# Convolution chain: unpadded even/odd-row images, 128-pixel tiles, basis convolutions as sixteen 32x32 tiles, strip transfers on two queues

## The edit

HI and LO become two planes each, one of even and one of odd rows, without padding columns, so that a tile of 128 pixels (one row of each of two steps of two) holds real pixels alone: 32 tiles, eight strips of four. The columns that a shifted strip wraps around are zeroed in the strips afterwards: by VectorE for the first strip, by ScalarE for the others. For the first strip, VectorE also makes the LS copy. The transfers of a strip are issued from two queues, SyncE's and ScalarE's, and the third stack TS takes four transfers a batch where it took three. The 1x1 and the 3x3 basis convolutions, before 16 and 48 recorded passes on the full array, are done on 32x32 tiles of it, batch by row quarter. ScalarE's copy of the sums falls away, VectorE adds to X from PSUM. Filling matmuls on X are put in ahead of and between the basis convolutions. The main parts:

```diff
-NT = H * PW // P
-STRIP_T = 5
-SL = STRIP_T * P
-S0 = SL + 2 * PW
+NT = PIX // P
+STRIP_T = 4
+SL = CR * W
+S0 = (CR // 2 + 1) * W
 TIT = 2 * STRIP_T
 STEPS = NT // TIT
-REST = NT - STEPS * TIT
-NDMA = 21
+NHI = 12
+NREST = 25
+NFIX = 6
+QP = 9
+PL = (H + 2) // 2 * W
...
-        HI = sb("HI", [P, PH * PW], F32R)[0]
-        LO = sb("LO", [P, PH * PW], F32R)[0]
-        P1 = sb("P1", [P, PH * PW])[0]
-        HS = [sb(f"HS{i}", [P, B, S0], F32R)[0] for i in range(2)]
-        LS = [sb(f"LS{i}", [P, B, S0], F32R)[0] for i in range(2)]
-        TS = [sb("TS0", [96, B, SL], F32R, at=img_at)[0], sb("TS1", [96, B, SL], F32R, at=u_at)[0]]
+        HI = sb("HI", [P, 2, PL + 2], F32R)[0]
+        LO = sb("LO", [P, 2, PL + 2], F32R)[0]
+        HS = [sb(f"HS{i}", [P, B, 2, S0], F32R)[0] for i in range(2)]
+        LS = [sb(f"LS{i}", [P, B, 2, S0], F32R)[0] for i in range(2)]
+        TS = [sb("TS0", [96, B, 2, SL // 2], F32R, at=img_at)[0], sb("TS1", [96, B, 2, SL // 2], F32R)[0]]
...
+        def plane_rows(m, k, t):
+            a = 1 + (k * CR // 2 + 1 - t) * W
+            return m[:, t, a:a + CR // 2 * W].rearrange("p (r c) -> p r c", c=W)
+        def chunk_rows(k, t):
+            return U[:, k * CH:(k + 1) * CH].rearrange("p (r t c) -> p r t c", t=2, c=W)[:, :, 1 - t, :]
+        def stack_hi(queue, s, half, batches):
+            for b in batches:
+                for g in range(3):
+                    m = S0 - g // 2
+                    queue.dma_start(HS[half][32 * g:32 * g + 32, b, :, 0:m].bitcast(F32),
+                                    HI[32 * b:32 * b + 32, :, bass.ds(s * (SL // 2) + g, m)].bitcast(F32)).then_inc(strip_hi[half], 16)
+        def stack_lo(queue, s, half):
+            for b in range(B):
+                for g, stack in enumerate((HS, LS)):
+                    queue.dma_start(stack[half][96:128, b, :, :].bitcast(F32),
+                                    LO[32 * b:32 * b + 32, :, bass.ds(s * (SL // 2) + g, S0)].bitcast(F32)).then_inc(strip_rest[half], 16)
+        def stack_third(queue, s, half, batches):
+            m = SL // 2 - 1
+            for b in batches:
+                for dy in (0, 2):
+                    queue.dma_start(TS[half][32 * dy:32 * dy + 32, b, :, 0:m].bitcast(F32),
+                                    LO[32 * b:32 * b + 32, :, bass.ds(s * (SL // 2) + dy // 2 * W + 2, m)].bitcast(F32)).then_inc(strip_rest[half], 16)
+                for h in range(2):
+                    queue.dma_start(TS[half][32:64, b, h, 0:m].bitcast(F32),
+                                    LO[32 * b:32 * b + 32, 1 - h, bass.ds(s * (SL // 2) + h * W + 2, m)].bitcast(F32)).then_inc(strip_rest[half], 16)
+        def wrapped(m, p, c):
+            return m[p, :, :, :].rearrange("p b t (r c) -> p (b t r) c", c=W)[:, :, c:c + 1]
...
+            def repeat_hi(half, count):
+                sp.wait_ge(strip_hi[half], 16 * NHI * count)
+                sp.dma_start(LS[half][0:96, :, :, :].bitcast(F32), HS[half][0:96, :, :, :].bitcast(F32)).then_inc(strip_rest[half], 16)
+            sp.wait_ge(hi_done, 3)
+            stack_hi(sp, 0, 0, (0, 1))
+            sp.wait_ge(lo_done, 3)
+            stack_third(sp, 0, 0, range(B))
+            sp.wait_ge(hi_done, 5)
+            stack_hi(sp, 1, 1, range(B))
+            repeat_hi(1, 1)
+            sp.wait_ge(lo_done, 5)
+            stack_third(sp, 1, 1, (2, 3))
...
-                    s = 2 * it + half
                     sp.wait_ge(tile_done, (2 * it + half - 1) * B * STRIP_T)
-                    stack_hi(s, half, SL)
-                    stack_lo(s, half, SL)
-                    stack_third(s, half, SL)
-                    repeat_hi(half, SL, it + 1)
-            sp.wait_ge(tile_done, (2 * STEPS - 1) * B * STRIP_T)
-            stack_hi(2 * STEPS, 0, REST * P)
-            stack_lo(2 * STEPS, 0, REST * P)
-            stack_third(2 * STEPS, 0, REST * P)
-            repeat_hi(0, REST * P, STEPS + 1)
...
+            gp.wait_ge(norm0_done, NCH)
+            def lo(n):
+                k, t = n // 2, 1 - n % 2
+                gp.wait_ge(hi_done, n + 1)
+                gp.tensor_tensor(plane_rows(LO, k, t), chunk_rows(k, t), plane_rows(HI, k, t).bitcast(F32), ALU.subtract).then_inc(lo_done, 1)
+            for n_lo in range(3):
+                lo(n_lo)
+            gp.wait_ge(lo_done, 3)
+            gp.wait_ge(w0_split, 1)
+            gp.tensor_copy(WB[96:128, :, :], WA[32:64, :, :]).then_inc(w0_moved, 1)
+            gp.wait_ge(w0_moved, 1)
+            for dy in range(3):
+                gp.tensor_copy(WC[32 * dy:32 * dy + 32, :], WA[64:96, dy, :]).then_inc(w0_moved, 1)
+                gp.wait_ge(w0_moved, dy + 2)
+            for n_lo in range(3, 2 * NCH):
+                lo(n_lo)
...
+            act.activation(SROW[:, 0:1], MHALF[:, 0:1], ACT.Relu)
+            for n in range(3):
+                hi(n)
+            act.wait_ge(hi_done, 3)
+            stack_hi(act, 0, 0, (2, 3))
             act.wait_ge(w_par, 16)
-            for k in range(NCH):
-                act.wait_ge(pw_conv_done, k + 1)
-                act.activation(rows(P1[0:64, :], 1 + k * CR, CR), pw_bank(k)[0:64, :].rearrange("p (r c) -> p r c", c=W), ACT.Relu,
-                               bias=PAR[0:64, PB:PB + 1]).then_inc(p1_lower_done, 1)
-                if k + 2 < NCH:
-                    hi(k + 2)
-            for q in range(4):
-                act.wait_ge(para_conv_done, q + 1)
-                act.activation(para_rows(q, 0), ps[4 + q % 2][0:64, :].rearrange("p (r c) -> p r c", c=W), ACT.Identity,
-                               bias=PAR[0:64, CB:CB + 1]).then_inc(para_even_done, 1)
-            with act.Fori(0, STEPS) as it:
-                for pair in range(STRIP_T):
-                    act.wait_ge(sums_transposed, it * TIT + 2 * pair + 2)
-                    act.activation(P1[:, bass.ds(it * 2 * SL + pair * 2 * P, 2 * P)], pair_bank(pair), ACT.Copy).then_inc(block0_in_sbuf, 1)
-            for pair in range(2):
-                g = STEPS * TIT + 2 * pair
-                n = min(2, NT - g)
-                act.wait_ge(sums_transposed, g + n)
-                act.activation(P1[:, g * P:(g + n) * P], pair_bank(pair)[:, 0:n * P], ACT.Copy).then_inc(block0_in_sbuf, 1)
+            act.wait_ge(rstd_ready, 1)
+            act.wait_ge(pw_edge_done, 1)
+            for b in range(2):
+                act.activation(pq_rows(b, 0, 8), pq_bank(b), ACT.Relu, bias=PAR[:, PB:PB + 1]).then_inc(pq_by_scalar, 1)
+            for b in range(2):
+                act.activation(pq_rows(b, 8, 1), pq_edge_bank(b), ACT.Relu, bias=PB8[:, 0:1]).then_inc(pq_by_scalar, 1)
+            act.wait_ge(pq_by_scalar, 2)
+            for b in range(2):
+                act.activation(PQ[0:E0, b, 1:1 + W], PQ[0:E0, b, 1:1 + W], ACT.Copy, scale=0.0).then_inc(pq_by_scalar, 1)
+            act.wait_ge(lo_done, 3)
+            stack_lo(act, 0, 0)
+            for j in (0, 2):
+                act.wait_ge(para_conv_done, j + 1)
+                act.activation(PO[:, j * CH:(j + 1) * CH], ps[j][:, :], ACT.Identity, bias=PAR[:, CB:CB + 1]).then_inc(para_by_scalar, 1)
+            for j in (1, 3):
+                act.wait_ge(pt_done, j + 1)
+                act.activation(PT[:, 4 * j:4 * j + 4, :, :, :].rearrange("p u b h e -> p (u b h e)"), ps[4 + j][:, :], ACT.Copy).then_inc(pt_by_scalar, 1)
+            for n in range(3, 2 * NCH):
+                hi(n)
+            def fix(half, count, rest):
+                act.wait_ge(strip_hi[half], 16 * NHI * count)
+                act.wait_ge(strip_rest[half], rest)
+                for m, p, c in ((HS, slice(0, 32), 0), (HS, slice(64, 96), W - 1), (HS, slice(96, 128), 0),
+                                (LS, slice(0, 32), 0), (LS, slice(64, 96), W - 1), (TS, slice(0, 96), W - 1)):
+                    act.activation(wrapped(m[half], p, c), wrapped(m[half], p, c).bitcast(F32), ACT.Copy, scale=0.0).then_inc(strip_fixed[half], 1)
+            act.wait_ge(lo_done, 5)
+            stack_lo(act, 1, 1)
+            stack_third(act, 1, 1, (0, 1))
+            fix(1, 1, 16 * NREST)
+            act.wait_ge(lo_done, 2 * NCH)
+            with act.Fori(1, STEPS) as it:
+                for half in range(2):
+                    act.wait_ge(tile_done, (2 * it + half - 1) * B * STRIP_T)
+                    stack_lo(act, 2 * it + half, half)
+                    stack_third(act, 2 * it + half, half, (0, 1))
+                    fix(half, it + 1, 16 * NREST * it + (16 * (NREST - 1) if half == 0 else 16 * NREST))
...
+            def fill_x(n):
+                for _ in range(n):
+                    pe.matmul(ps[7][:, W:W + 256], X[:, 0:P], X[:, 0:256], start=True, stop=True)
+            pe.wait_ge(x_in[0], 16)
+            fill_x(12)
             pe.wait_ge(w_pw, 64)
-            for k in range(NCH):
-                pe.wait_ge(norm0_done, k + 1)
-                if k >= 4:
-                    pe.wait_ge(p1_lower_done, k - 3)
```

(190 more changed lines are left out.)

121 lines of the change are left out of this document (57 added, 64 removed).

## The program it belongs to

```python
def _L0_conv_ref(x, W, pw, pb, cw, cb):
    para = relu(_conv2d(x, pw, pb, 0))              # 32 -> 16 channels, 1x1
    para = _conv2d(para, cw, cb, 1).reshape(B, BASES, P)   # 16 -> 16, 3x3
    xu = conv_general_dilated_patches(x, (3, 3), (1, 1), [(1, 1), (1, 1)]).reshape(B, g, J, P)
    t = einsum('goje,bgjp->bgoep', W.reshape(g, Og, J, BASES), xu)
    out = einsum('bgoep,bep->bgop', t, para)
```

## The kernel as it stood

| | before |
|---|---|
| time, median of 3 | 419.45 us |
| profiled execution, its own time | 420.92 us |
| its span | 419.1 us |
| TensorE busy | 386.3 us (92%) |
| VectorE busy | 273.9 us (65%) |
| ScalarE busy | 57.1 us (14%) |
| GpSimd busy | 96.6 us (23%) |
| mean granted TensorE clock | 0.983 |
| HS to LS copy, issue to landing (median of 6) | 6.8 us |
| other strip transfers, issue to landing (median) | 2.1 us |

### One profiled run, no edit

One profiled execution on the slowest core, in us unless ns is written; L12 is line 12 of the kernel. 1 busy time (PEld: TensorE's weight loads), 2 busy tenths in 40 slices (PEclk: granted clock), 3 DMA queues, 4 the chain that ended last, 5 costly groups with the idle time before them and its releaser, 6 DMA issues.

```text
span 419.1 us, 8316 instructions
## 1 busy us (share of the span) xinstructions
PE 386.3 (92%) x3210; PEld 266.4 (64%) x3210; DVE 273.9 (65%) x479; ACT 57.1 (14%) x97; POOL 96.6 (23%) x230
## 2 busy tenths in 40 slices
PE   0799799999999999999999999979899989799991
PEld 0344588888888888888888888732237662267670
DVE  4981367777877887787787788864343276831155
ACT  0721000000000000000000000041004107752200
POOL 6687500588820000000000000015001006700000
PEclk9999799999999999999999999999999999999998
DMA  6276768155545535626714400049920000000023
GB/s 206 65 179 153 177 146 215 27 138 121 139 113 126 160 86 136 176 61 146 182 34 104 127 2 0 1 101 204 235 51 2 4 2 0 2 2 5 3 85 119
DMA packets 19650, 40.17 MB, mean 96 GB/s; under 512 B 7329, under 2 KB 8225, under 8 KB 19041
## 3 DMA queue, kind: packets, MB, share of 16 engines
q1 hardware_dynamic: 18848, 38.63, 36.5%
q10 hardware_dynamic: 768, 1.08, 1.0%
HBM read 4.62 MB, written 2.10 MB: 16 GB/s over the span
## 4 chain that ended last, share of the span: by engine, by line
PE 72%; SPq 9%; DVE 9%; DMA 5%; issue 2%; ACT 1%; POOL 0%; DVEq 0%; POOLq 0%
PE ps L771 21%; PE ps L772 21%; PE ps L773 7%; SPq L334 5%; PE ps L962 5%; PE ps L946 4%; PE ps L806 3%; PE ps L823 3%; PE ps L891 2%; PE ps L915 2%; DMA LS<-HS 2%; SPq L386 2%; DMA X<-in_x 2%; SPq L371 2%; DVE RED L1022 1%
## 5 line engine op out<-in xcount | busy, mean ns | idle before, releaser
L771 PE MATMUL ps<-WA,HS 128*128 128x512 f32 x396 | 160.6, 406 | 1.4 <-DMA LS<-HS 1.4
L772 PE MATMUL ps<-WB,LS 128*128 128x512 f32 x396 | 157.7, 398 | 0.0
L1040 DVE TENSOR_TENSOR PROD<-ps,PT 128x512 f32<-128x512 f32 x132 | 91.2, 691 | 46.3 <-PE ps L773 42.0
L1022 DVE TENSOR_REDUCE RED<-PROD 128x32 f32<-128x512 f32 x132 | 89.2, 676 | 0.0
L771 PEld LDWEIGHTS ps<-WA,HS 128*128 128x128 f32 x396 | 75.8, 191 | 20.5 <-issue 1.5
L772 PEld LDWEIGHTS ps<-WB,LS 128*128 128x128 f32 x396 | 75.7, 191 | 16.5
L773 PE MATMUL ps<-WC,TS 96*128 96x512 f32 x132 | 52.9, 401 | 0.0
L456 POOL MEMSET IMG<- 128x67 f32 x1 | 0.2, 154 | 153.9 <-DVE X L1029 153.9
L658 ACT ACTIVATE P<-ps 128x256 f32 x15 | 5.8, 384 | 207.5 <-PE ps L786 207.5
L806 PE MATMUL ps<-REPL,ONE 128*128 128x256 f32 x120 | 29.2, 397 | 1.8 <-DVE X L1224 1.3
L823 PE MATMUL ps<-SK,WE 128*32 128x512 f32 x256 | 28.2, 594 | 1.9 <-DMA SK<-IMG 1.9
(11 more groups left out here) (199 smaller groups left out, 325.3 us busy)
## 6 DMA issues: line engine op xcount, KB each, us to landing
HS<-HI SPq DMA_DIRECT2D x72, 96.5 KB, 2.1
LS<-HS SPq DMA_DIRECT2D x6, 1158.0 KB, 6.8
TS<-LO SPq DMA_DIRECT2D x72, 80.0 KB, 2.1
SK<-IMG SPq DMA_DIRECT2D x32, 131.8 KB, 2.8
HS<-LO SPq DMA_DIRECT2D x24, 96.5 KB, 2.1
LS<-LO SPq DMA_DIRECT2D x24, 96.5 KB, 2.1
X<-in_x SPq DMA_DIRECT2D x4, 512.0 KB, 5.6
out_x<-OT SPq DMA_DIRECT2D x8, 256.0 KB, 2.0
```

Of the source, the lines that this page charges most:

```text
L771: pe.matmul(ps[b][:, :], px(HS, dy * PW), WA[:, dy, :], start=(dy == 0), stop=False)
L772: pe.matmul(ps[b][:, :], px(LS, dy * PW), WB[:, dy, :], start=False, stop=False)
L1022: ve.tensor_reduce(RED[j % 2][:, 32 * b:32 * b + 32], PROD[b % 2][:, :].rearrange("p (o e) -> p o e", e=E0), AX.X, ALU.add).then_inc(sum_d ...
L1040: ve.tensor_tensor(PROD[b % 2][:, :].rearrange("p (o e) -> p o e", e=E0), ps[b][:, :].rearrange("p (o e) -> p o e", e=E0), para.rearrange( ...
```

## Measured

The edit saved 5.1% of the run time.

The kernel takes 401.22 us after the change (median of five, 398.11 to 402.46), against 421.38 us before in the same comparison (median of five); the ratio is 0.9493, with a 95% interval of 0.9438 to 0.9548, some 21 us less. Ratios leave out executions more than 1.5% above the shortest of their kernel. The execution profiled after is the shortest of the five (398.11 us), and executions of one kernel differ by 1 to 2%; so in what follows the starts and waits of profiles are compared, and spans only with that in mind.

A forecast was written before the change was run, and what follows sets the result against it. Before block 0, SyncE's queue and the HS to LS copy were taken to bind, then TensorE, busy throughout block 0. Gains of 14 (start), 6.7 (one tile less) and 1 (clock) summed to 22, so 397.5 us, range 391 to 406.

The forecast's parts named there:

- an earlier start of block 0: Ahead of block 0: it starts near 33 us instead of 47.6, 14.5 us less, of which 14 are kept.
- one tile less: Block 0: 224.5 us for 33 tiles, 6.8 us a tile with the slow first ones; one less saves 6.7.
- the clock at the start: First matmuls of block 0: the slow clock there may shorten by about 1 us.
- Before block 0 the chain is SyncE's queue: Ahead of block 0: SyncE issues the first strip one transfer after the other, then waits 7.8 us for HS to LS.
- a 3x3 convolution of 6.3 us: Basis path: 192 passes on 32x32 tiles take about 6.3 us, where the full array took 20.9.
- The start at 33 us: Block 0 starts near 33 us: first strip's transfers landed by 33, basis path with evictions and transposes ending near 33.
- The term of 14 us: Gain kept from block 0 starting near 33 instead of 47.6 us, 14.5 us less.
- 31 forecast: First strip: SyncE's 6 HS and 16 TS transfers are issued by 31 us and landed by 33.
- the 3x3 convolution beginning near 23 us: Basis path: the 3x3 convolution starts near 23 us, after the ReLUs.
- The steady strips: Later strips: loading takes about 8 + 2 + 7 us, then ScalarE's zeroing, 20 in all, within 26.7 us.
- The forecast's way to a slower time: Strips: halved pieces stretch a load to 32 us, six strips wait 5 us each, about 443 us; slower: chance 0.04.

## Review

### Why the prediction was right, and where it missed

I predicted 397.5 us (391 to 406) and a gain of 22, added up from 14 for an earlier start of block 0, 6.7 for one tile less and 1 for the clock at the start; measured were 401.2 us and some 21 us. The way it was to come held, three of its sizes did not: the start gave 10.5, the clock 2.7, and a faster pace of the tiles, which was put at nothing, 1.5. That the sum still came out close is in part luck: 3.5 us too much at the start stand against 3.2 too little in the other two.

**The main cause.** Block 0, 213 us of matmuls one behind the other, starts earlier: 37.1 us where it was 47.6, 10.5 of the 21.6 us by which its end moved. Two paths ended within 1.3 us of each other in front of it, and both had to be shortened. The one is the loading of the first strip, with the copy of its stack HS to its stack LS as the last transfer; the other is the basis path, from the normalisation over the 1x1 and the 3x3 basis convolution to the transposed maps. With the first strip's transfers alone spread over two queues, in the kernel before, the copy was issued 7.9 us earlier and block 0 started only 0.3 us earlier; the ratio was 0.9985. With all the change but a 3x3 basis convolution about as long as before (18.8 us, by doing it three times) block 0 started at 47.7 us and the ratio was 0.9775 where the whole change has 0.9493. With all the change but the second queue, it started at 44.0. The convolution on 32x32 tiles alone, in the kernel before, was not run; by the profile before, the copy that landed at 47.5 us would have held the start. The other half of the gain was there without the earlier start: in the run with the long convolution block 0 ended at 260.8 us, 11.3 earlier than before (272.1). The convolution on 32x32 tiles takes 6.6 us for its 96 matmuls (192 records), 20.8 on the full array. By the Trainium skill, "TensorEngine Tiling (Array Packing)", Key Properties, different tiles load weights and multiply in parallel; the trace agrees with 6.6 us against 20.8.

**"Before block 0 the chain is SyncE's queue" was incomplete.** This step of the prediction was read off the chain of waits, which shows the path that ended last and not the one 1.3 us behind it (the last transpose of the basis maps ended at 46.2, the copy landed at 47.5). The forecast did go on to price the basis path beside it, with a 3x3 convolution of 6.3 us (6.6 measured), and that saved it.

**The start at 33 us was too early by 4.** The term of 14 us measured 10.5. The transfers were near their forecast: the first strip's were all issued by 32.3 us (31 forecast), and block 0 did not wait for them. The step that failed is the 3x3 convolution beginning near 23 us: it began at 26.8. GpSimd makes three copies of the 3x3 weights ahead of the reciprocal root, and their transfer lands at 12.0 us; the root is done at 13.9, and the normalisation waits 2.6 us for it. With the root put first it is done at 12.0 and block 0 starts at 33.6 us. The rest, 1.1 us and more, is the start of the 1x1 convolution, which ran at 0.58 of full clock after 3.0 us without a matmul. That part differs from one execution to the next: with the root in its place and the 3x3 convolution done three times, the gap was 2.3 us, the 1x1 convolution ran at 1.00, and the 3x3 began at 25.1. So the root accounts for 1.8 of the 3.8 us by which the 3x3 convolution was late, and the clock of that one profile for 1.7.

**The clock at the start was put at 1 us and gave 2.7.** Before, the first 14 matmuls ran at 0.50, the 1.2 GHz level, behind a stretch in which TensorE was busy for 2.7 of 4.9 us, and took 6.1 us; after, the first 14 take 3.35. Both halves of the 2.7 us could be had from the profile before: 14 matmuls at 0.44 us, where later ones take 0.23. After, and in the runs with a later convolution, without the filling matmuls, or with the root first, TensorE goes from the transposes into block 0 with a wait of 0.9 us or less and no matmul is slow. In the kernel before with only the first strip's transfers on two queues, the 1.4 us wait for the copy was gone, the first 14 took 3.4 us, and block 0 ended at 269.0 us, 3.1 earlier, though it had started only 0.3 earlier: there the second queue gave the clock and hardly the start. With all the change but the second queue it waited 8.2 us, and the first seven took 3.1 us.

**One tile less was right on TensorE.** Forecast 6.7, measured 6.6 us a tile; with a tile left out of the kernel before, TensorE was through 6.7 us earlier, block 0 5.3, the time 3.7 (1.0 to 6.3). The kernel with a tile less has two of VectorE's additions of a chunk to X among its last tiles, and there the difference went. Not forecast: each tile takes 6.59 in place of 6.64 us, 1.5 us in all. All three profiles of the old form have 6.64, and the four of the new form in which no strip is waited for 6.58 to 6.59. What that is was not tried.

**The steady strips had room, as forecast.** From the first issue to the last zeroed column of a strip 20 us were forecast and 21.9 measured, with 26.4 to be had. The way was not quite the forecast one: the copy of HS to LS was to land last, but it is SyncE's TS transfers behind it that do, issued until 108.9 us in a strip that was free at 90.0. The forecast's way to a slower time, a strip not loaded in time, is real, and the second queue is what stands against it: with all 37 issues of a strip on SyncE they took 30.0 us, TensorE waited 19.2 us for six strips, and the kernel took 437.5 us, 1.03 of before. The forecast priced such waits alone (5 us for each of six strips, at 32 us a load); after five of the six, 8 to 14 matmuls ran at half clock as well, and block 0 grew by 34.0 us where its waits were 19.2. The Trainium skill, "DMA: Bandwidth & Descriptors", Rules for kernel authors, says that spreading transfers over issuing engines adds no bandwidth and only saves issue time. The runs agree as to where the gain lies: with one queue the DMA engines were busy for 0.43 to 0.51 of the time while strips were loaded, the issue time was the limit, and saving it is worth some 34 us (a ratio of 0.9493 and not 1.0298).

### What to carry to other kernels

The chain of waits names one path. Before shortening it, look for the others that end at the same place, and price the second one: that is how much earlier the first alone can bring the start (at most 1.3 us by the profile before, 0.3 measured, where both together gave 10.5). Price the matmuls behind a wait too: here a wait of 1.4 us was followed by 14 at half clock, which cost 2.7 us more, twice the wait. When strips get shorter, count the issues of a strip against its matmuls, as the number of transfers does not shrink with it. And keep waits for late transfers away from an in-order engine that still owes a short result to the critical path, such as a root for a normalisation.

### What the runs showed of the hardware that was not expected

What follows block 0 is the same code in all eight kernels and yet took 145.5 to 153.6 us in their profiles. Windows of its first and third 30 us, of the change and of the kernel with the root first (columns as above), and what TensorE waited for in the latter:

```profile
250.44:280.44 30.00, 27.57 (x316) 10.63 (x318) 13.89 (x24) 6.19 (x10) 7.82 (x7) 0.94 0.74 176
...
310.44:340.44 30.00, 26.45 (x282) 12.07 (x268) 20.73 (x69) 15.70 (x30) 13.47 (x17) 1.00 0.00 1
```

```profile
247.20:277.20 30.00, 25.73 (x308) 10.53 (x306) 14.84 (x25) 6.20 (x10) 7.83 (x7) 1.00 0.72 163
...
307.20:337.20 30.00, 27.50 (x351) 13.71 (x323) 15.19 (x60) 9.27 (x16) 10.12 (x13) 0.89 0.01 2
```

```profile
PE ps L907 <- DMA SK<-IMG: 3.2, 1, 3.2
```

The first stretch runs at 0.94 in one and 1.00 in the other, the third at 1.00 and 0.89, and only one of the two waits 3.2 us for a transfer. A change of 2 us ahead of it can be seen in the start of block 0 and not in the time of a few runs.

An issue on SyncE's queue took 0.6 us alone, but the first two behind the copy of HS to LS took 3.43 us together, and 3.36 with one queue, where later pairs took 1.2 to 1.5. In the profile before, the twelve HS issues behind the first copy took 12.2 us, where such twelve took 7.83 with none just ahead. So issues behind the large copy were slow each time, and that is part of why 37 issues took 30 us; what holds them was not tried.
